# Graph attention and transformer layer: weight vectors by TensorE, single fp32 products, fp32 scores in four row groups

## The chip, the cores and the metric

The kernel runs on all 8 cores of one Trainium2 chip. Each core takes 8 of the 64 samples of the batch and all the weights; the cores do not talk to each other. The metric is the device time of the slowest core, in microseconds (us).

## The reference, cut to what matters

Each sample is 128 nodes by 256 features. The first layer is a graph attention with one head, the second a transformer layer with 8 heads of 32 features; both see the same 128 x 128 adjacency.

```python
def L0(h, W, a, beta, mask):                # graph attention
    h = einsum('bnc,cf->bnf', h, W)
    s1, s2 = h @ a[:F], h @ a[F:]
    e = leaky_relu(s1[:, :, None] + s2[:, None, :], 0.2) * mask
    att = softmax(e, axis=2)
    return elu(att @ h + beta * h)

def L1(x, ...):                             # transformer layer, adjacency as mask
    q, k, v = heads of x @ w_qkv
    attn = softmax(where(mask == 0, -inf, q @ k.T * 32 ** -0.5))
    o = (attn @ v) @ w_proj + b_proj
    return o + layernorm(o) * ln_gamma + ln_beta

h = maximum(layernorm(x), 0);  x = x + L0(h, ...)
h = maximum(layernorm(x), 0);  x = x + L1(h, ...)
```

## The kernel before

A core works on 8 units (u, one sample each) in 4 groups (g) of two. Every engine has its instructions in an order written out by hand, with semaphores between engines; an engine does nothing later in its list while an earlier one waits. TensorE works in fp32 accumulators of 8 banks.

*Setup.* SyncE issues all loads on one queue: x of group 0, two broadcasts of `a`, W, adjacency, beta, x of group 1, wq, the rest. VectorE forms W times a as two extra columns of `wx` (`gat_a_products`, L731, four custom reductions), ScalarE rounds `wx` to fp32r (`wx_hi`, L568), VectorE takes the rest (`wx_lo`, L736). All wait for `gat_loaded`, one semaphore over five loads.

*Graph stage, for each group.* VectorE statistics (L743, L747), GpSimd rstd by a power and the normalised z (L1044, L1050), four TensorE transposes (L253), ScalarE `h_hi` (L580), VectorE `h_lo` (L752), then the product with `wx` as three fp32r products (lo x hi, hi x lo, hi x hi, each over two halves: L246), ScalarE `hw` (L585), a transpose that spreads s2 over rows (L275), VectorE masked sum, leaky and maximum (L766, L771, L776), ScalarE exponential (`p0_exp`, L590), VectorE `beta_sum` and inverse (L780, L781), transpose of p (L281), VectorE adds beta times the identity (`p0_copy`, L788), product with h (`att0`, L288), ScalarE exponential (L599), VectorE minus 1 and ELU (L794, L800), GpSimd adds x (`middle_x`, L1065).

*Attention stage.* For each group: transposes of z (L253), q, k and v as three fp32r products each (12 matmuls of 256 columns each, L246). q and k are kept as fp16 high and low parts (L609, L613 on ScalarE, L752, L818 on VectorE). For group 0 they are spread over a zeroed block tile on VectorE and each score needs 3 matmuls of 512 columns (L343); for groups 1 to 3 twelve small DMAs per group stack high and low parts along the contraction (`stack_qk`), and each head needs one fp16 matmul of 96 rows (L348). For each unit and each half c of four heads: a mask product (L338) and scores into bank `att[c]`, maxima (L844), four exponentials with sums (`p_exp`, L628), four transposes (`p_turn`, L358), a copy (L637). Then `av` (8 products of 32 output rows each, L369), the inverse sums replicated on VectorE and turned (`inv_turn`, L378), `normalise` (L858), bias and projection (L388, L390), statistics (L863, L865), `centre`, `residual`, and the result on GpSimd (units 0 to 5) or VectorE (6, 7), and a store. `wq` is split as a whole: high part on ScalarE (L572), low part on GpSimd (L1033).

Of the kernel before, what the change touches and what calls it, by code (L numbers as in the profile page):

```python
# [5 lines left out]
ALU = mybir.AluOpType  # L13
# [4 lines left out]
F16 = mybir.dt.float16  # L18
# [9 lines left out]
def gat_transformer(nc, x, adj, gat_w, gat_a, gat_beta, w_qkv, w_proj, b_proj, ln_gamma, ln_beta, out):  # L28
# [12 lines left out]
    STACK = 3 * HD  # L41
    POOL_UNITS = 6
    assert N == P and C == 2 and NG == 4

    with ExitStack() as ctx:
# [16 lines left out]
        wx_hi = sb("wx_hi", [P, C, DS], F32R)  # L62
        wx_lo = sb("wx_lo", [P, C, DS], F32R)
# [4 lines left out]
        a_rows = sb("a_rows", [P, 2, D])  # L68
        a_scratch = sb("a_scratch", [P, 2, C, D])
        gbeta = sb("gbeta", [P, 1])  # L70

# [16 lines left out]
        rstd = [per_group(f"rstd{k}_", [P, PAIR]) for k in range(3)]  # L88
        z = per_group("z", [P, GW])
        h_hi = per_group("h_hi", [P, C, TOK], F32R)  # L90
        h_lo = per_group("h_lo", [P, C, TOK], F32R)
        hw = per_group("hw", [P, PAIR, DS])
        e0 = per_group("e0", [P, PAIR, N])
# [3 lines left out]
        beta_sum0 = per_group("beta_sum0_", [P, PAIR])  # L97
# [4 lines left out]

        qk = per_group("qk", [P, 4, C, TOK], F16)
        v = per_group("v", [P, PAIR, D])

        stack = [sb(f"stack{i}", [P, 2, HC, C, TOK], F16) for i in range(2)]

        k_spread = stack[0]
        neg_max = per_group("neg_max", [P, PAIR, H])
        p = [sb(f"p{u}", [P, H, N]) for u in range(2)]  # L110
        p_t = [sb(f"p_t{u}", [P, H, N]) for u in range(2)]
        sums = per_group("sums", [P, PAIR, H])
        inv_sum = per_group("inv_sum", [P, PAIR, H])
        inv_rep = per_group("inv_rep", [P, PAIR, H, HD])
        inv_t = per_group("inv_t", [P, PAIR, C * N])
        o_t = per_group("o_t", [P, PAIR, C * N])
        res = per_group("res", [P, GW])
        y = exp_h

        att = [ctx.enter_context(nc.psum_tensor(f"att{c}", [P, HC, N], F32)) for c in range(C)]
        att_t = [ctx.enter_context(nc.psum_tensor(f"att_t{c}", [P, HC, N], F32)) for c in range(C)]
        bk = [ctx.enter_context(nc.psum_tensor(f"bank{i}", [P, 512], F32)) for i in range(4)]

        Z0 = [bk[i][:, :] for i in (0, 3, 3, 0)]
        HW = [bk[i][:, :] for i in (1, 2, 0, 1, 1, 3, 0, 1)]
        P0 = [bk[i][:, :] for i in (2, 2, 3, 0)]
        ATT0 = [bk[i][:, :] for i in (2, 2, 2, 3)]
        Z1 = [bk[i][:, :] for i in (0, 2, 1, 0)]
        Q = [bk[i][:, :] for i in (1, 2, 2, 2)]  # L130
        K = [bk[i][:, :] for i in (3, 0, 1, 0)]
        V = [bk[i][:, :] for i in (1, 0, 3, 3)]
        AV = [bk[i][:, :] for i in (3, 2, 2, 0, 0, 0, 0, 0)]
        INV = [bk[i][:, :] for i in (2, 1, 3, 1, 3, 3, 1, 2)]
        PROJ = [bk[i][:, :] for i in (1, 0, 2, 1, 2, 3, 1, 3)]

        x_loaded = [sem(f"x_loaded{g}") for g in range(NG)]
        gat_loaded, wq_loaded, late_loaded = sem("gat_loaded"), sem("wq_loaded"), sem("late_loaded")
        out_stored = sem("out_stored")  # L140
        warm_ready, pool_const, ident_cleared = sem("warm_ready"), sem("pool_const"), sem("ident_cleared")
        pick_steps = sem("pick_steps")
        w_steps, wx_hi_ready = sem("w_steps"), sem("wx_hi_ready")
        wx_ready, w_hi_ready, w_ready = sem("wx_ready"), sem("w_hi_ready"), sem("w_ready")
        mask_ready = sem("mask_ready")
# [28 lines left out]

        def broadcast(ap, n):
            return ap.rearrange("(a n) -> a n", a=1).broadcast_to([P, n])

        def flat(tile):
            return tile[:, :, :].rearrange("p c t -> p (c t)")

        block = ctx.enter_context(nc.Block())

        GAT_LOADS, LATE_LOADS = 16 * 5, 16 * 4

        @block.sync
        def _(sp):
# [977 lines left out]
```

## Time and profile before

| what | before |
|---|---|
| median of 3 runs | 99.32 us (99.29 to 100.59) |
| profiled execution, span of its slowest core | 98.4 us |
| spans of the 8 cores | 94.2 to 98.4 us |
| TensorE busy | 81.2 us (83%) |
| VectorE busy | 72.1 us (73%) |
| ScalarE busy | 57.6 us (59%) |
| GpSimd busy | 47.9 us (49%) |

Busy time is a union of intervals: matmuls overlap in the pipeline, so a group's mean duration times its count is more than its busy time. What one more matmul costs is read from how long a stretch of them takes in the chain that ended last.
### The profile page before, as it was taken

Reading aid. Unit: us, or ns where it says so; the run is one execution under the profiler, and the core shown is the slowest. Engines: PE = TensorE matmul, PEld = TensorE weight load, DVE = VectorE, ACT = ScalarE, POOL = GpSimd, SP = SyncE. Lnnn points to the kernel's source line nnn. Section 1 sums busy time; section 2 is a strip of 40 time slices with the busy share of each in tenths; the row PEclk is TensorE's granted clock in tenths of the full one; section 3 lists DMA queues with packets and bytes.
Section 4 is the critical chain, followed back from the end, with each engine's and each line's share of the span. In section 5 each row is a group of like instructions: output and inputs, shape, how many; then the busy total and the mean of one; then the engine's idle time right before and its main releaser. Section 6 shows DMA issues by size and latency. Waiting matters only on the chain.

```text
span 98.4 us, 1944 instructions; the slowest of 8 cores (94.2 to 98.4 us)
## 1 busy us (share of the span) xinstructions
PE 81.2 (83%) x609; PEld 62.0 (63%) x609; DVE 72.1 (73%) x187; ACT 57.6 (59%) x208; POOL 47.9 (49%) x91
## 2 busy tenths in 40 slices
PE   5967009993595989989999999999999999999720
PEld 1313009772494936889788898976778777677400
DVE  4700696589969998999996936368879586779781
ACT  5000137552083455635479989989989989976100
POOL 6180057999005383944975800000329884727930
PEclk9999955699759999999999999999999999999998
DMA  1488994000000000000014424433443103010131
GB/s 21 120 155 284 294 211 127 0 0 0 0 0 0 10 0 0 3 0 3 0 38 103 103 57 106 106 86 81 107 107 87 53 3 105 2 53 3 57 109 53
DMA packets 6854, 6.52 MB, mean 66 GB/s; under 512 B 1051, under 2 KB 6588, under 8 KB 6844
## 3 DMA queue, kind: packets, MB, share of 16 engines
q1 hardware_dynamic: 6844, 6.39, 24.8%
q8 instruction: 5, 0.08, 0.4%
q14 instruction: 5, 0.04, 0.2%
HBM read 2.98 MB, written 1.05 MB: 41 GB/s over the span
## 4 chain that ended last, share of the span: by engine, by line
PE 59%; DVE 17%; DMA 9%; ACT 6%; SPq 3%; issue 2%; POOLq 1%; POOL 0%; DVEq 0%
PE bank L246 17%; DMA xs<-in_x_dram 9%; PE bank L390 9%; PE att_t L358 8%; DVE beta_sum L780 5%; PE bank L369 5%; PE att L338 4%; PE bank L288 4%; PE att L348 3%; PE att L343 3%; DVE h_lo L752 3%; PE bank L388 3%; ACT p L590 2%; PE bank L253 2%; PE bank L378 2%
## 5 line engine op out<-in xcount | busy, mean ns | idle before, releaser
L628 ACT ACTIVATE p<-att,neg_max 128x128 f32<-128x128 f32 x64 | 22.8, 381 | 1.2 <-DVE neg_max L844 1.2
L1038 POOL TENSOR_TENSOR var_eps<-moments,eps 128x2 f32<-128x2 f32 (+1 forms) x16 | 3.5, 220 | 38.1 <-DVE moments L865 21.1
L844 DVE TENSOR_REDUCE neg_max<-att 128x4 f32<-128x512 f32 x16 | 10.9, 684 | 4.7 <-PE att L348 4.6
L628 ACT ACTIVATION_READ_ACCUMULATOR p<-att,neg_max 128x1 f32 x64 | 14.1, 220 | 0.0
L246 PE MATMUL bank<-wx_hi,h_lo 128*128 128x258 f32 x16 | 6.0, 376 | 6.5 <-DVE h_lo L752 6.3
L396 PE MATMUL att<-warm 128*128 128x512 bf16 x29 | 9.8, 476 | 1.2 <-DVE warm L890 1.2
L1044 POOL TENSOR_TENSOR rstd<-var_eps,minus_half 128x2 f32<-128x2 f32 (+1 forms) x16 | 10.4, 651 | 0.6
L637 ACT ACTIVATE p_t<-att_t 128x512 f32<-128x512 f32 x16 | 9.7, 615 | 1.6 <-PE att_t L358 1.1
L358 PE MATMUL att_t<-ident,p 128*128 128x128 f32 x64 | 9.7, 277 | 0.0
L246 PE MATMUL bank<-h_hi,wq_lo 128*128 128x256 f32 x32 | 9.7, 302 | 0.0
L390 PE MATMUL bank<-wp,o_t 128*128 128x256 f32 x32 | 9.0, 405 | 0.0
L246 PE MATMUL bank<-h_lo,wq_hi 128*128 128x256 f32 x32 | 9.0, 282 | 0.0
L246 PE MATMUL bank<-h_hi,wq_hi 128*128 128x256 f32 x32 | 9.0, 282 | 0.0
L246 PEld LDWEIGHTS bank<-wx_hi,h_lo 128*128 128x128 f32 x16 | 3.9, 246 | 7.7 <-DVE h_lo L752 7.7
L1065 POOL TENSOR_TENSOR x<-x,xs 128x512 f32<-128x512 f32 x4 | 5.1, 1276 | 6.2 <-DVE x L800 6.2
L599 ACT ACTIVATE exp_h<-bank,inv_sum 128x256 f32<-128x256 f32 x8 | 3.4, 471 | 7.9 <-PE bank L288 7.9
L358 PEld LDWEIGHTS att_t<-ident,p 128*128 128x128 f32 x64 | 7.0, 141 | 1.2 <-issue 1.0
L288 PE MATMUL bank<-hw,p_t 128*128 128x256 f32 x16 | 5.0, 444 | 3.0 <-DVE p_t L788 3.0
L396 PEld LDWEIGHTS att<-warm 128*128 128x128 bf16 x29 | 3.5, 123 | 5.2 <-issue 3.0
L253 PE MATMUL bank<-ident,z 128*128 128x128 f32 x32 | 5.8, 311 | 1.0 <-POOL z L1050 1.0
L568 ACT ACTIVATE wx_hi<-wx 128x516 fp32r<-128x516 f32 x1 | 0.6, 632 | 9.9 <-DVE wx L731 9.9
L246 PEld LDWEIGHTS bank<-h_hi,wq_lo 128*128 128x128 f32 x32 | 6.1, 191 | 0.5 <-issue 0.3
(93 smaller groups left out, 234.6 us busy)
## 6 DMA issues: line engine op xcount, KB each, us to landing
stack<-qk SPq DMA_DIRECT2D x36, 64.0 KB, 2.0
xs<-in_x_dram SPq DMA_DIRECT2D x4, 256.0 KB, 9.4
out_dram<-exp_h SPq DMA_DIRECT2D x8, 128.0 KB, 1.7
wq<-in_L_gnn_w_qkv_dram SPq DMA_DIRECT2D x1, 768.0 KB, 10.6
a_rows<-in_L_gnn_a_dram SPq DMA_DIRECT2D x2, 128.0 KB, 5.5
wx<-in_L_gnn_W_dram SPq DMA_DIRECT2D x1, 256.0 KB, 5.9
wp<-in_L_gnn_w_proj_dram SPq DMA_DIRECT2D x1, 256.0 KB
lnb<-in_L_gnn_ln_beta_dram SPq DMA_DIRECT2D x1, 128.0 KB
```

The costliest lines, as they stand in the source:

```text
L246: mm = pe.matmul(dst, lhs(i, c), rhs(j, c), start=(n == 0), stop=(n == 3 * C - 1))
L253: mm = pe.transpose(dst[:, c * TOK + b * N:c * TOK + (b + 1) * N], z[g][:, b * D + c * P:b * D + (c + 1) * P], ident[:, :])
L288: mm = pe.matmul(ATT0[g][:, b * D:(b + 1) * D], p0_t[g][:, b, :], hw[g][:, b, 0:D], start=True, stop=True)
L358: mm = pe.transpose(att_t[c][:, h, :], p[u % 2][:, c * HC + h, :], ident[:, :])
L369: mm = pe.matmul(AV[u][h * HD:(h + 1) * HD, c * N:(c + 1) * N], v[g][:, b, hh * HD:(hh + 1) * HD], p_t[u % 2][:, hh, :], start=True, stop= ...
L390: mm = pe.matmul(PROJ[u][:, 0:D], o_t[g][:, b, c * N:(c + 1) * N], wp[:, c, :], start=False, stop=(c == C - 1))
L396: pe.matmul(att[0][:, :, :].rearrange("p h n -> p (h n)"), warm[:, 0:P], warm[:, :], start=True, stop=True)
L628: ins = act.activation(p[u % 2][:, hh, :], att[c][:, h, :], ACT.Exp, bias=neg_max[g][:, b, hh:hh + 1], accum_out=sums[g][:, b, hh:hh + 1])
L637: act.activation(p_t[u % 2][:, c * HC:(c + 1) * HC, :], att_t[c][:, :, :], ACT.Copy).then_inc(p_t_ready, 1)
L844: dve.tensor_reduce(neg_max[g][:, b, c * HC:(c + 1) * HC], att[c][:, :, :], AX_X, ALU.max, negate=True).then_inc(max_ready, 1)
L1044: pool.tensor_tensor(rstd[k][g][:, cols], var_eps[k][g][:, cols], minus_half[:, cols], ALU.pow).then_inc(rstd_ready[k], 1)
L1065: pool.tensor_tensor(x1[g][:, :], x1[g][:, :], xs[g][:, :], ALU.add).then_inc(x1_ready, 1)
```

## The change

The arithmetic is rewritten in places and all orders are new.

- Loads: x of group 0 in two halves and then all other x on SyncE's queue, wq behind them; W, adjacency and beta are issued by ScalarE, `a` by GpSimd as four rows of 128 (no broadcast).
- W times a: W is turned (4 transposes), `a` is turned, 4 matmuls of 2 columns make the two columns of `wx`, with ScalarE copies between.
- Graph product: 2 fp32 matmuls of 258 columns for each unit in place of 6 fp32r ones; `h_lo`, `wx_hi`, `wx_lo` are gone. Units 0 and 1 are centred on VectorE and scaled by rstd in the copy of hw.
- p is scaled and has beta times the identity added before its transpose (`p0_scale`), so the copy of the transpose goes to ScalarE; `beta_sum` is gone. ELU, minus 1 (folded into ln_beta) and the addition of x are two VectorE operations (`fold`, `middle_x`).
- Scores: q and k stay fp32; a unit's mask goes to four banks (256 columns each), and each head is one fp32 matmul of 32 rows in the row group where its q and k lie. The stack DMAs, the block tile, `q_low`, `k_low` and the spreads are gone; k is copied by VectorE. All 8 units use banks 2, 3, 6 and 7; `mask_product(u + 1)` waits until all eight exponentials of unit u are done. p and p_t have 4 buffers.
- The last two units take rstd by a square root on ScalarE and a reciprocal on VectorE.

```diff
-            for k in range(2):
-                a_k = gat_a[k * D:(k + 1) * D, :].rearrange("d a -> (d a)")
-                sp.dma_start(a_rows[:, k, :], broadcast(a_k, D)).then_inc(gat_loaded, 16)
-            sp.dma_start(wx[:, :, 0:D], gat_w.rearrange("(c p) f -> p c f", p=P)).then_inc(gat_loaded, 16)
+            act.dma_start(wx[:, :, 0:D], gat_w.rearrange("(c p) f -> p c f", p=P)).then_inc(w_loaded, 16)
...
+            def w_turn():
...
+                for f in range(C):
+                    for c in range(C):
+                        mm = pe.transpose(banks[:, WT, f * D + c * P:f * D + (c + 1) * P], wx[:, c, f * P:(f + 1) * P], ident[:, :])
+                mm.then_inc(w_turned, 1)
...
+            def wa_product():
...
+                for c in range(C):
+                    for f in range(C):
+                        mm = pe.matmul(banks[:, WA, 8 + 2 * c:10 + 2 * c], wt[:, f, c * P:(c + 1) * P],
+                                       a_t[:, :].rearrange("p (k f) -> p f k", f=C)[:, f, :], start=(f == 0), stop=(f == C - 1))
...
+            def gat_product(u):
...
+                for c in range(C):
+                    mm = pe.matmul(banks[:, HW[u], 0:DS], h0[u // PAIR][:, u % PAIR, c, :], wx[:, c, :], start=(c == 0), stop=(c == C - 1))
...
+            def mask_product(u):
...
+                for r in range(HC):
+                    pe.matmul(banks[:, S[u][r], 0:C * N], ident_bf[:, :], mask_add[:, :].unsqueeze(1).broadcast_to([P, C, N]),
+                              start=True, stop=False, skip_group_check=True)
...
+            def scores(u):
...
+                for c in range(C):
+                    for r in range(HC):
+                        mm = pe.matmul(banks[:, S[u][r], c * N:(c + 1) * N], q[g][r * HD:(r + 1) * HD, c, tok],
+                                       k[g][r * HD:(r + 1) * HD, c, tok], start=False, stop=True, skip_group_check=True)
+                mm.then_inc(scores_done, 1)
...
+                dve.scalar_tensor_tensor(out=p0[g][:, b, :], in0=p0[g][:, b, :], scalar=inv_sum0[g][:, b:b + 1], in1=beta_ident[:, :],
+                                         op0=ALU.mult, op1=ALU.add).then_inc(p0_scaled, 1)
...
+                dve.scalar_tensor_tensor(out=unit(x1, u, n), in0=banks[:, ATT0[u], (u % PAIR) * D:(u % PAIR + n) * D], scalar=0.0,
+                                         in1=unit(exp_h, u, n), op0=ALU.max, op1=ALU.add).then_inc(x1_ready, n)
```

TensorE's new order in the attention stage, without its other waits: `z1_turn(0), mask_product(0), p0_turn(6, 2), att0(4, 2), k(0), q(0), att0(6, 2), scores(0), z1_turn(1), bias_product(0), v(0), q(1), z1_turn(2)`; then, each line after the exponentials of the unit before:

```text
mask 1, scores 1, k 1, v 1, z1 3, v 2
mask 2, inv_turn 0, scores 2, q 2, q 3, v 3
mask 3, scores 3, inv_turn 1, inv_turn 2, k 2, k 3, p_turn 0 (both halves)
mask 4, scores 4, p_turn 1, av 0, p_turn 2, proj 0
mask 5, scores 5, inv_turn 3, inv_turn 4, av 1, av 2, bias 1, p_turn 3, proj 1, p_turn 4 (first half)
mask 6, scores 6, p_turn 4 (second half), inv_turn 5, av 3, p_turn 5, av 4, bias 2, proj 2, p_turn 6 (first half)
mask 7, scores 7, inv_turn 6, av 5, p_turn 6, bias 3, proj 3, bias 4, proj 4, p_turn 7, av 6, proj 5, ..., av 7, proj 7
```

In ScalarE's order the copy of the first half of p_turn 1 stands before the exponentials of unit 4, and that of the second half of p_turn 4 before those of unit 6. In GpSimd's order `wq_low` and the additions of ln_beta for units 0 and 1 stand before the rstd and z of the attention stage's first group.

## Rows read from the trace of the kernel before

**Rows 1.** Stretches of 5 us: length, busy us of each engine, clock share, DMA

```profile
15.00:20.00 5.00, 4.93 (x22) 3.98 (x21) 3.26 (x12) 2.92 (x5) 4.13 (x11) 0.59 0.17 53
...
50.00:55.00 5.00, 5.00 (x37) 4.16 (x36) 4.16 (x11) 4.52 (x20) 2.93 (x5) 1.00 0.38 91
```

**Rows 2.** Chain that ended last, in order of time: start us, us, what

```profile
3.64 8.58 DMA xs<-in_x_dram
...
14.64 2.95 PE bank L246 x12
...
21.75 2.99 DVE beta_sum L780
...
29.72 1.33 DVE beta_sum L780
```

**Rows 3.** Timeline, first 40 us: start us, us, engine, line, out<-in

```profile
2.19 0.43 SPq L195 DMA_DIRECT2D wx<-in_L_gnn_W_dram  x1
...
3.96 0.75 DVE L743 BATCH_NORM_STATS2 stats<-xs 128x6 f32<-128x256 f32 x2 [0.69 <-DMA xs<-in_x_dram]
...
10.45 0.42 DVE L731 CUSTOM_DVE_ANT_0 a_scratch<-wx,a_rows 128x256 f32<-128x256 f32 x1 [5.45 <-DMA gbeta<-in_L_gnn_beta_dram]
...
11.95 0.63 ACT L568 ACTIVATE wx_hi<-wx 128x516 fp32r<-128x516 f32 x1 [9.94 <-DVE wx L731]
...
21.12 3.59 POOL L1033 TENSOR_TENSOR wq_lo<-wq,wq_hi 128x1536 fp32r<-128x1536 f32 x1
...
38.35 0.36 PE L246 MATMUL bank<-h_hi,wq_lo 128*128 128x256 f32 x1
```

**Rows 4.** Chain that ended last, pieces of the attention stage

```profile
49.70 0.65 PE att L343 x3
...
50.35 2.87 PE bank L246 x24
...
73.63 1.48 PE bank L246 x12
...
81.46 0.57 PE bank L369 x16
...
82.04 0.58 PE att_t L358 x4
...
82.62 0.22 PE att L338
...
82.84 0.23 PE att L348 x4
...
83.06 0.22 PE bank L378 x2
...
83.29 0.44 PE att_t L358 x4
...
83.72 0.31 PE bank L388
...
84.03 1.06 PE bank L390 x4
```

**Rows 5.** Timeline, ScalarE, two neighbouring exponentials of one group

```profile
80.33 0.36 ACT L628 ACTIVATE p<-att,neg_max 128x128 f32<-128x128 f32 x1
...
80.67 0.36 ACT L628 ACTIVATE p<-att,neg_max 128x128 f32<-128x128 f32 x1
```

**Rows 6.** Groups of instructions by line and shape: busy us, mean ns, idle before

```profile
L844 DVE TENSOR_REDUCE neg_max<-att 128x4 f32<-128x512 f32 x16 | 10.9, 684 | 4.7 <-PE att L348 4.6
...
L1050 POOL TENSOR_SCALAR z<-x,neg_mean,rstd 128x256 f32<-128x256 f32 x8 | 4.8, 608 | 0.4
...
L585 ACT ACTIVATE hw<-bank 128x258 f32<-128x258 f32 x8 | 2.9, 381 | 3.5 <-PE bank L246 3.4
...
L580 ACT ACTIVATE h_hi<-bank 128x512 fp32r<-128x512 f32 x4 | 2.4, 593 | 1.2 <-PE bank L253 1.2
```

**Rows 7.** Timeline, VectorE, after the last projection

```profile
94.14 0.43 DVE L863 BATCH_NORM_STATS2 stats<-bank 128x6 f32<-128x256 f32 x1 [0.23 <-PE bank L390]
```

More of the change, by code:

```diff
@@ L101, in gat_transformer @@
         x1 = per_group("x1_", [P, GW])
-        qk = per_group("qk", [P, 4, C, TOK], F16)
+        q = per_group("q", [P, C, TOK])
+        k = per_group("k", [P, C, TOK])
         v = per_group("v", [P, PAIR, D])
[L106 to L112, printed above, removed]
@@ L237, in _ @@
+            for u in range(B):
+                store(u)
             sp.wait_ge(out_stored, 16 * B)
@@ new lines, in p0_turn, with att0 @@
+            def p0_turn(u, n):
+                pe.wait_ge(p0_scaled, u + n)
+                for b in range(u % PAIR, u % PAIR + n):
+                    mm = pe.transpose(banks[:, P0[u], b * N:(b + 1) * N], p0[u // PAIR][:, b, :], ident[:, :])
+                mm.then_inc(p0_turned, n)
+            def att0(u, n):
+                pe.wait_ge(p0_t_ready, u + n)
+                for b in range(u % PAIR, u % PAIR + n):
+                    mm = pe.matmul(banks[:, ATT0[u], b * D:(b + 1) * D], p0_t[u // PAIR][:, b, :], hw[u // PAIR][:, b, 0:D],
+                                   start=True, stop=True)
+                mm.then_inc(att0_done, n)
@@ new lines, in _ @@
+            a_t_copy()
+            wt_copy()
+            h0_copy(0, 1)
+            h0_copy(1, 1)
+            wa_copy()
+            hw_copy(0)
+            hw_copy(1)
+            h0_copy(2, 2)
+            p0_exp(0)
+            wq_high()
+            hw_copy(2)
+            p0_t_copy(0, 1)
+            p0_exp(1)
+            h0_copy(4, 2)
+            hw_copy(3)
+            h_exp(0, 1)
+            bias_high()
+            h0_copy(6, 2)
+            p0_t_copy(1, 1)
+            hw_copy(4)
@@ L664, in _ @@
+            hw_copy(5)
+            h_exp(1, 1)
+            p0_exp(2)
+            hw_copy(6)
+            p0_exp(3)
+            hw_copy(7)
+            p0_exp(4)
+            p0_exp(5)
+            p0_t_copy(2, 2)
+            p0_exp(6)
+            p0_exp(7)
+            h_exp(2, 2)
+            p0_t_copy(4, 2)
             h1_high(0)
-            h_exp(2)
-            q_high(0)
-            p0_exp(3)
-            k_high(0)
+            p0_t_copy(6, 2)
+            h_exp(4, 2)
+            q_copy(0)
@@ L820, in spread @@
[L820 to L833 removed]
+                dve.scalar_tensor_tensor(out=flat(h_lo[g]), in0=banks[:, Z1[g], :], scalar=0.0, in1=flat(h_hi[g]).bitcast(F32),
+                                         op0=ALU.max, op1=ALU.subtract).then_inc(h1_lo_ready, 1)
@@ L928, in _ @@
[L928 to L946 removed]
+            moments_of(0, 2)
+            moments_of(0, 3)
@@ L959, in _ @@
             maxima(2, 1)
-            q_low(3)
+            inverse(2)
+            inverse_rep(2)
             maxima(3, 0)
+            maxima(3, 1)
+            k_copy(2)
+            k_copy(3)
+            inverse(3)
+            inverse_rep(3)
+            maxima(4, 0)
+            maxima(4, 1)
             normalise(0)
-            k_low(3)
-            maxima(3, 1)
-            inverse(2)
+            residual(0)
             stats_2(0)
-            normalise(1)
-            centre(0)
-            maxima(4, 0)
```

1314 lines of the change are left out of this document (655 added, 659 removed).

## Prediction, on record before the result

> **What bounds the kernel now.** I read the busy time in stretches of 5 us first. From 45 us to 90 us TensorE is busy in all of every stretch (one of nine stands in [rows 1]) at full clock, while before that it is not: between 15 and 20 us it is busy but at 0.59 of its clock, and other stretches have gaps. So there are two regimes. From the first q product, at 38.35 us [rows 3], to the last projection, whose end releases VectorE at 94.14 us [rows 7], TensorE's queue sets the time: 55.8 us. Ahead of it a chain of dependent small steps sets the time, and TensorE is only one link. The chain that ended last says which steps [rows 2]: a DMA until 12.2 us, products at low clock from 14.64 us, and two tiny VectorE operations (`beta_sum`, two elements a partition) that take 2.99 and 1.33 us. The first of these ends at 24.74 us, just as GpSimd's `wq_lo` (21.12 + 3.59 = 24.71 us, [rows 3]) ends: it waited for GpSimd's operation. After the last projection 98.4 - 94.1 = 4.3 us of statistics, result and store are left. The timeline of the start shows that x of group 0 is there at 3.96 us, but W times a starts at 10.45 us, when the last of five loads has landed, and `wx_hi` at 11.95 us [rows 3].
>
> The sum is 38.35 + 55.8 + 4.3 = 98.4 us; the median of the runs, 99.32 us, is 0.9 us above this span, and I add those 0.9 us to every span below.
>
> **Part 1, the front: first graph product at 8.3 us in place of 14.64.** W is now issued at the very start, beside x, and not at 2.19 us behind x and two broadcasts. The 256 KB of x of group 0 took about 3.2 us from issue to its first reader [rows 3]; two such loads together I give 4.5 us. Thirteen warming matmuls of 512 columns, 0.43 us each at the 1.2 GHz level and half that at 2.4 GHz, hold TensorE's list until about 6.3 us, so the load is hidden behind them by 1.8 us; if that cover is gone (W at 8 us), every microsecond beyond counts. Then: four transposes 0.44 [rows 4], copy of 512 columns 0.6 [rows 6], four tiny products and a copy of 4 elements, nowhere in the trace, between 0.3 us (as two small operations) and 1.0 us (as two full ones), taken as 0.9 with the hand-overs, 2.0 us in all: 8.3 us. Gain 6.3 us.
>
> **Part 2, the graph stage: 18.4 us from the first product to the first k product, in place of 23.7.** Before: 38.35 - 14.64 = 23.7 us. It loses the two stalls on the chain (4.3 us), `h_lo`, and GpSimd's addition of x. It does not get the whole of that, because three queues are filled. ScalarE's is the longest: 8 copies of hw 3.0 us, 8 exponentials at 0.4 each 3.2 (0.34 and a little for the hand-over, [rows 5]), three 512-column copies 1.8 [rows 6], five copies of turned p (new, 128 or 256 columns, priced like hw, 0.38) 1.9, three ELU exponentials 1.5, the round of wq (1536 columns, three such copies less their fixed part) 1.5, bias 0.4, the next h_hi 0.6: 13.9 us, an estimate that takes the shapes not shown from the nearest shown. `wq_high` stands ahead of `hw_copy(2)`, `p0_t_copy(0)` and `p0_exp(1)`; wq lands no earlier than about 12 us, so ScalarE waits about 0.5 us there. The first exponential cannot begin before two products, a transpose and three VectorE steps are through, and each pair is a ring of ScalarE, VectorE, TensorE: I add 4.5 us of such waits with the 0.5, in all 18.4 us. GpSimd lies just inside this: its last z comes at about 15 us, after three pairs of rstd and z behind the loads of 8 us; z takes 1.2 us a pair [rows 6], and I take rstd and the two ln_beta additions at 1.2 each. With `wq_lo` 3.6 in between, z of group 0 is there at 15 + 3.6 + 3.6 = 22.2 us at the earliest. TensorE carries 8 fp32 products of 4 passes; two such products of 256 columns take 1.06 us as in the projection [rows 4], so 8.5 us against 8 x 0.72 before (half a 1.48 us v product, [rows 4]): 2.7 us more work, in gaps of the ring as long as the clock is high. k begins at 8.3 + 18.4 = 26.7 us.
>
> **Part 3, TensorE's queue from there.** Before, by the prices of [rows 4]: last graph product 1.1; three z turns 1.3; q, k, v 4 x (2.87 + 1.48) = 17.4; masks 16 x 0.22 = 3.5; fp16 scores 12 x 0.23 = 2.8 and 4 x 0.65 = 2.6; turns of p 16 x 0.44 = 7.0; 0.14 more after each `av` = 1.1; turned sums 1.8; `av` 8 x 0.57 = 4.6; bias 2.5; projections 8.5. That is 54.2 us, and 1.6 us of waits and warming make 55.8: the prices hold.
>
> After, all stays but the masks (four of 256 columns cost what two of 512 do, one of them before k) and the scores. Their price is the open one. A unit has 8 products of 32 rows, 128 weights' columns and 128 moving columns, in two passes, so 16 instructions. Lower bound: `av`, the same count in four column groups, 0.57 us [rows 4]; its weights have only 32 columns. 
>
> The 0.14 us is what the Trainium skill, in "TensorEngine Tiling (Array Packing)", Key Properties, calls a drain when the tiling mode changes, a rule against this change, which changes the mode twice more a unit; the trace agrees in the 0.58. The same section lets different tiles load weights and multiply in parallel; that alone would make the scores 0.57 us, which is the first rival.
>
> Sum: 54.2 - 5.4 + 8.8 - 0.4 = 57.2 us. Removed at no gain: 36 stack DMAs, `q_low`, `k_low`, the spreads; TensorE never waited long for them.
>
> Does the single set of score banks bind? The ring of a unit is mask 0.44, scores 1.1, first maxima 0.68 [rows 6], 8 exponentials at a pitch of 0.34 [rows 5] = 2.75, hand-overs 0.2: 5.2 us, seven times 36 us, below 57. TensorE needs 3.6 us of other work in each turn of it. By its new order it has 4.1, 4.8, 4.4, 4.2, 3.5, 4.3 and 4.0 us. Only unit 4 is short, and units 4 and 6 start their exponentials late, because a copy of a p turn that TensorE does after the scores stands ahead of them. I take 0.9 us for these and 0.6 for the last `normalise`, which nothing covers: 57.2 + 1.5 = 58.7.
>
> **Sum.** 26.7 + 58.7 + 4.3 (the end has the same steps; the square root runs beside `centre`) = 89.7 us of span, 90.6 us of time: front -6.3, graph stage -5.3, attention stage +2.9.
>
> **Rivals.**
> - *Row groups overlap in full*, loads too. For: `av` at 0.036 us an instruction. Against: its weights are a quarter as wide. 8 x 0.53 less: 86.4 us. Chance 0.18.
> - *The ring of score banks binds.* VectorE has graph work of later groups between maxima, ScalarE has copies; 1 us more in each of 7 turns: 97.6 us. Chance 0.11.
> - *The graph stage stays a chain at low clock.* For: 0.59 of the clock at 15 to 20 us. Half of the 8.5 us of fp32 products at half clock adds 4.2: 94.8 us. Chance 0.14.
> - *W or wq lands late*, and the front gains only 2 us: 94.9 us. Chance 0.04.
> - *Row groups do not overlap* (the other side): 2.5 + 0.3 against 1.1 is 1.7 us more a unit in TensorE's queue and in the ring, 13.6 us: 104 us. It decides from (99.3 - 90.6) / 8 = 1.1 us more a unit, scores at 2.2 us. Against: the four `av` groups. Chance 0.06.
> - *Both stages shorter than worked out* (ScalarE's waits 2 us, full overlap): 84 us. Chance 0.04.
> - The forecast, 90.6 us: the remaining 0.43, from 88 to 93.5 us.
>
> **How the numbers follow.** The likeliest is 90.6. The range leaves out 84 us and 104 us and half of the ring's case: 85.5 to 97.5. A measurement of this kernel tells about 2% from no change, that is 97.3 to 101.3. Faster: all but the serial groups and half of the ring's case, 0.88; same 0.06; slower 0.06.
>
> **What would show it.** First graph product near 8.3 us; no VectorE operation that ends with `wq_lo`; the first k product near 27 us; `scores` of a unit at 1.1 us (0.57 and 2.5 are the rivals); TensorE busy in all stretches behind 30 us with gaps ahead of masks 5 and 6 only; 4.3 us after the last projection. The prediction is wrong if TensorE waits before most masks, if the clock is low behind 10 us, or if the graph stage takes over 21 us.

## The result and the profile after

The changed kernel takes 94.59 us (median of four, 93.81 to 95.36) beside 99.72 us of the kernel before on the same chip: ratio 0.943, 95% interval 0.936 to 0.951. It is faster by 5.7%, where 8.8% was forecast. Some executions of these kernels are slower, with a lower granted clock on some cores: medians are over all runs, ratios and their intervals are of the undisturbed ones. The profiled execution took 94.7 us, with spans of 89.0 to 92.9 us on the eight cores; the slowest is core 4 (before, core 1), and all rows below are its rows unless they say otherwise.

The busy line of the page, and the stretches of 5 us that answer to [rows 1] (with one more; columns as there):

```profile
PE 79.0 (85%) x679; PEld 60.9 (66%) x679; DVE 59.1 (64%) x162; ACT 58.6 (63%) x213; POOL 42.6 (46%) x89
```

```profile
15.00:20.00 5.00, 4.36 (x19) 3.22 (x18) 1.25 (x5) 2.91 (x7) 5.00 (x9) 0.66 0.01 5
20.00:25.00 5.00, 4.11 (x23) 2.96 (x21) 4.53 (x9) 3.34 (x11) 3.70 (x3) 1.00 0.00 0
25.00:30.00 5.00, 3.62 (x17) 2.26 (x16) 4.83 (x19) 3.18 (x12) 1.76 (x4) 1.00 0.03 7
...
50.00:55.00 5.00, 5.00 (x48) 4.64 (x40) 1.79 (x4) 4.04 (x19) 0.00 (x0) 1.00 0.00 0
```

The two regimes are still there. At 50 us TensorE is full, and VectorE and GpSimd have far less to do than in [rows 1]. From 15 to 20 us TensorE is at 0.66 of its clock, and VectorE, busy for 1.25 us of the five, mostly waits. GpSimd is the engine that is full there. From 20 us on it is VectorE.

The chain that ended last, which answers to [rows 2] in its first part and to [rows 4] in its second:

```profile
1.64 9.50 DMA xs<-in_x_dram
11.16 0.75 DVE stats L750 x2
...
17.07 2.60 PE banks L248 x8
...
20.83 1.68 DVE p L801
...
22.51 0.75 DVE exp_h L806
...
43.29 0.66 PE banks L327 x16
43.95 3.04 PE banks L282 x24
...
62.25 2.90 ACT p L625 x16
65.20 0.61 PE banks L318 x4
...
71.79 0.59 PE banks L334 x4
...
76.14 0.44 PE banks L334 x4
...
82.38 0.57 PE banks L351 x16
...
83.27 1.06 PE banks L366 x4
...
88.84 0.42 DVE stats L760
```

`beta_sum` (L780 before) is off the chain. A load of x is still on it, now that of group 1, which lands only at 11.14 us, and there is a new VectorE step of 1.68 us, `p0_scale` (L801). The scores of a unit (L327 x16) are 0.66 us. The timeline, which answers to [rows 3] (start, length, engine, line, out<-in, and in brackets the idle time ahead with what ended it):

```profile
5.88 0.19 PE L220 MATMUL banks<-ident,a_rows 4*128 4x4 f32 x1 [0.69 <-DMA a_rows<-in_L_gnn_a_dram]
...
6.88 0.60 PE L214 MATMUL banks<-ident,wx 128*128 128x128 f32 x4
...
8.17 1.05 PE L227 MATMUL banks<-a_t,wt 128*128 128x2 f32 x8 [0.25 <-ACT wt L557]
...
9.72 1.91 PE L248 MATMUL banks<-wx,h 128*128 128x258 f32 x8
...
16.26 1.47 ACT L569 ACTIVATE wq_hi<-wq 128x1536 fp32r<-128x1536 f32 x1
...
16.65 2.29 POOL L1090 TENSOR_SCALAR z<-xs,neg_mean,rstd 128x256 f32<-128x256 f32 x4
16.66 0.34 DVE L801 SCALAR_TENSOR_TENSOR p<-p,inv_sum,beta_ident 128x128 f32<-128x128 f32 x1
...
18.92 3.44 POOL L1075 TENSOR_TENSOR wq_lo<-wq,wq_hi 128x1536 fp32r<-128x1536 f32 x1
...
20.83 1.68 DVE L801 SCALAR_TENSOR_TENSOR p<-p,inv_sum,beta_ident 128x128 f32<-128x128 f32 x1
...
22.31 0.66 POOL L1071 TENSOR_TENSOR lnb<-lnb,minus_one 128x256 f32<-128x256 f32 x1
22.43 0.83 DVE L806 SCALAR_TENSOR_TENSOR exp_h<-exp_h,xs 128x256 f32<-128x256 f32 x1
...
23.74 0.42 DVE L811 SCALAR_TENSOR_TENSOR x<-banks,exp_h 128x256 f32<-128x256 f32 x1
...
33.43 0.39 PE L282 MATMUL banks<-h_hi,wq_lo 128*128 128x256 f32 x1
...
65.20 0.61 PE L318 MATMUL banks<-mask_add,ident_bf 128*128 128x256 bf16 x4 [0.58 <-ACT p L625]
```

The reader is to see three things. The first graph product starts at 9.72 us, 4.9 us earlier than before. From it to the first product of q and k are 33.43 - 9.72 = 23.7 us, exactly as many as before (38.35 - 14.64). And the same VectorE instruction, L801 on 128x128 elements, takes 0.34 us at 16.66 and 1.68 us at 20.83: the second begins inside GpSimd's `wq_low` (18.92 + 3.44 = 22.36 us) and ends 0.15 us after it. The step behind it, `fold` (L806), takes 0.83 us, beside GpSimd's addition to ln_beta (L1071, until 22.97 us), and 0.38 at 25.84 us, when GpSimd reads nothing.

From the first k product to the end of the last projection are 55.4 us (88.84 - 33.43; before 55.8), the tail behind it is 4.1 us (before 4.3). So on the slowest core the gain is almost wholly the front. On the others it is not: by medians over the eight cores the first graph product moved from 13.35 to 9.95 us and the first k product from 36.5 to 31.9, and a core's own graph stage went from 23.5 to 20.9 us. It is as long as before only on core 4, where x of group 1 came last. The attention stage is 55.4 us on all.

One tie holds the graph stage together. GpSimd turns x of group 1 and of the two groups behind it into z and has `wq_low` next in its list: on seven of the eight cores it did not wait for the high part of wq at all, on core 2 for 0.19 us. x of unit 0 then starts 1.38 us after the end of `wq_low` on every core, and the first k product 9.7 us behind that (10.7 on core 1). In that time it is VectorE that is full: 4.83 of the five us from 25 to 30 on core 4.

**Theory and rivals.** The question is where the graph stage's 5.3 us went. The theory: VectorE's new operations with both inputs in SBUF wait for GpSimd's long `wq_low`. The rivals: fp32 products at low clock, as the prediction's third rival had it; the late load of x; the order of TensorE's list. A second question is why the scores cost 0.66 us and not 1.1.

### The profile page after: what moved, and what is told of

It reads as the page before. It is cut to its first block, busy times and chain, and to the rows that moved or that the text cites. A ratio compares the mean times of both kernels' runs of the same rounds, so it can differ in the third digit from the quotient of the medians.

```text
span 92.9 us, 2038 instructions; the slowest of 8 cores (89.0 to 92.9 us)
## 1 busy us (share of the span) xinstructions
PE 79.0 (85%) x679; PEld 60.9 (66%) x679; DVE 59.1 (64%) x162; ACT 58.6 (63%) x213; POOL 42.6 (46%) x89
## 3 DMA queue, kind: packets, MB, share of 16 engines
q1 hardware_dynamic: 3132, 3.44, 12.0%
HBM read 2.72 MB, written 1.05 MB: 41 GB/s over the span
## 4 chain that ended last, share of the span: by engine, by line
PE 56%; DVE 19%; DMA 10%; issue 5%; ACT 5%; POOL 1%; SPq 1%; DVEq 0%; ACTq 0%; POOLq 0%
PE banks L282 16%; DMA xs<-in_x_dram 10%; PE banks L334 7%; PE banks L366 7%; PE banks L327 6%; PE banks L351 4%; PE banks L318 4%; ACT p L625 3%; DVE exp_h L806 3%; PE banks L248 3%; DVE p L801 3%; PE banks L360 2%; PE banks L340 2%; DVE x L811 2%; DVE e L777 2%
## 5 line engine op out<-in xcount | busy, mean ns | idle before, releaser
L625 ACT ACTIVATE p<-banks,neg_max 128x128 f32<-128x128 f32 x64 | 22.5, 386 | 1.9 <-DVE neg_max L832 1.9
L625 ACT ACTIVATION_READ_ACCUMULATOR p<-banks,neg_max 128x1 f32 x64 | 14.5, 227 | 0.0
L832 DVE TENSOR_REDUCE neg_max<-banks 128x4 f32<-128x512 f32 x16 | 10.3, 685 | 3.8 <-PE banks L327 3.8
L633 ACT ACTIVATE p_t<-banks 128x512 f32<-128x512 f32 x16 | 9.0, 634 | 2.6 <-PE banks L334 2.5
L1084 POOL TENSOR_TENSOR rstd<-var_eps,minus_half 128x1 f32<-128x1 f32 (+1 forms) x15 | 9.6, 638 | 1.0 <-POOL neg_mean L1082 0.3
L282 PE MATMUL banks<-h_hi,wq_lo 128*128 128x256 f32 x32 | 9.4, 294 | 0.0
L334 PE MATMUL banks<-ident,p 128*128 128x128 f32 x64 | 9.1, 278 | 0.0
L282 PE MATMUL banks<-h_lo,wq_hi 128*128 128x256 f32 x32 | 9.0, 282 | 0.0
L282 PE MATMUL banks<-h_hi,wq_hi 128*128 128x256 f32 x32 | 9.0, 281 | 0.0
L248 PE MATMUL banks<-wx,h 128*128 128x258 f32 x32 | 8.9, 417 | 0.0
L327 PE MATMUL banks<-k,q 32*128 32x128 f32 x128 | 5.8, 296 | 0.0
```

Source lines behind the costliest of these rows:

```text
L248: mm = pe.matmul(banks[:, HW[u], 0:DS], h0[u // PAIR][:, u % PAIR, c, :], wx[:, c, :], start=(c == 0), stop=(c == C - 1))
L282: mm = pe.matmul(dst, lhs(i, c), rhs(j, c), start=(n == 0), stop=(n == 3 * C - 1))
L327: mm = pe.matmul(banks[:, S[u][r], c * N:(c + 1) * N], q[g][r * HD:(r + 1) * HD, c, tok], k[g][r * HD:(r + 1) * HD, c, tok], start=False, ...
L334: mm = pe.transpose(banks[:, PT[u][j], i * N:(i + 1) * N], p[u % NBUF][:, j * HC + i, :], ident[:, :])
L625: ins = act.activation(p[u % NBUF][:, pos, :], banks[:, S[u][r], c * N:(c + 1) * N], ACT.Exp, bias=neg_max[g][:, b, r, c:c + 1], accum_out ...
L633: act.activation(p_t[u % NBUF][:, j * HC:(j + 1) * HC, :].rearrange("p h n -> p (h n)"), banks[:, PT[u][j], :], ACT.Copy).then_inc(p_t_rea ...
```

## Experiments on the graph stage

The first four ran on one chip. Of each core I give the start of its first k product, as a median over the eight; the changed kernel has 31.9 us there, from 29.5 to 33.4.

**Load wq later.** The load queue waits for x of group 1 before it issues wq.

```
+            sp.wait_ge(x_loaded[2], 16)
             sp.dma_start(wq[:, :, :], w_qkv.rearrange("(c p) f -> p c f", p=P)).then_inc(wq_loaded, 16)
```

> SyncE issues the load of wq only when x of group 1 has landed; nothing else changes. Theory of the loads (x of group 1 lands at 11.2 us because it shares the DMA engines with 768 KB of wq, and all units behind unit 1 start from it): x of group 1 lands near 8 us, the first k product moves from 33.4 us to about 30.5 us, the time falls by 2 to 3 us (ratio to after near 0.975); wq lands later, and ScalarE has slack for it until 16.3 us. Theory of the port (GpSimd's low part of wq holds up VectorE): the start of that low part is what counts, so the gain is below 1 us. Theory of the clock (TensorE at half clock behind a gap): the gap gets shorter, gain 1 to 2 us.

92.67 us, ratio 0.923 (0.914 to 0.933). x of group 1 came at 6.5 to 8.1 us in place of 7.1 to 11.2, and the first k product at a median of 30.2 us, the last core's at 31.8 in place of 33.4. So the late x is a cause: `wq_low`, which had started at 18.9 us on the last core, starts at 17.3, and the first k product follows it by the same 14.5 us. There is a limit to it: `wq_low` now waits 0.3 to 2.4 us for the high part of wq on every core. And `p0_scale` of unit 1 still took 2.1 to 2.5 us.

**Another order on TensorE.** The turns of the second pair's scores before the turn of z.

```
             s2_turn(0)
-            z0_turn(2, 2)
             s2_turn(1)
+            z0_turn(2, 2)
```

> TensorE turns s2 of unit 1 ahead of the z of group 1 and not behind it. If the order of the list is what delays the graph stage, unit 1's maximum comes 3 us earlier (12.5 in place of 15.5 us), its exponential stands ahead of the split of wq no more than before, and the time falls by 1 to 2 us. Theory of the loads: nothing behind group 1 can begin earlier, ScalarE's list still has the copy of group 1's h ahead of both exponentials, so under 0.5 us. Theory of the port: p0_scale of unit 1 (1.7 us, stalled) stays where it is, since ScalarE's exponential of unit 1 stays behind hw_copy of unit 2: no gain.

93.69 us, 0.928 (0.911 to 0.945); first k product 31.9 us as a median, from 30.7 to 32.6. Its interval overlaps the changed kernel's 0.936 to 0.951: no clear gain.

**wq_low in six pieces.** The same subtraction in instructions of 256 columns.

```
-                pool.tensor_tensor(flat(wq_lo), flat(wq), flat(wq_hi).bitcast(F32), ALU.subtract).then_inc(w_ready, 1)
+                for c in range(C):
+                    for j in range(3):
+                        cols = slice(j * D, (j + 1) * D)
+                        ins = pool.tensor_tensor(wq_lo[:, c, cols], wq[:, c, cols], wq_hi[:, c, cols].bitcast(F32), ALU.subtract)
+                ins.then_inc(w_ready, 1)
```

> GpSimd makes the low part of wq in six instructions of 256 columns in place of one of 1536. Theory of the port: VectorE's p0_scale of unit 1 (1.68 us on core 4, 2.7 us on others, ending with the one long instruction) falls to under 0.9 us, fold of unit 0 starts about 1 to 2 us earlier, and the time falls by 1 to 1.5 us; GpSimd's total grows by some 0.5 us. Theory of the loads or of the clock: p0_scale may get shorter, but the first k product does not move by over 0.5 us.

91.51 us (91.33 to 91.87), 0.912 (0.904 to 0.919). Its timeline on the slowest core, core 3:

```profile
15.35 0.34 DVE L801 SCALAR_TENSOR_TENSOR p<-p,inv_sum,beta_ident 128x128 f32<-128x128 f32 x1
...
17.08 4.57 POOL L1078 TENSOR_TENSOR wq_lo<-wq,wq_hi 128x256 fp32r<-128x256 f32 x6
...
18.15 0.48 DVE L801 SCALAR_TENSOR_TENSOR p<-p,inv_sum,beta_ident 128x128 f32<-128x128 f32 x1
...
18.98 0.53 DVE L806 SCALAR_TENSOR_TENSOR exp_h<-exp_h,xs 128x256 f32<-128x256 f32 x1 [0.34 <-ACT exp_h L603]
...
20.40 0.42 DVE L811 SCALAR_TENSOR_TENSOR x<-banks,exp_h 128x256 f32<-128x256 f32 x1
```

GpSimd now needs 4.57 us for what took 3.44, and the kernel is faster all the same: `p0_scale` is 0.48 us inside the split operation in place of 1.68, `fold` 0.53 in place of 0.83 (0.72 to 0.86 on the other seven cores, so hardly less), and x of unit 0 is done (20.40 + 0.42) while GpSimd is still at it. On the eight cores `p0_scale` of unit 1 took 0.35 to 0.94 us in place of 1.7 to 3.0, and the first k product came at 28.4 to 30.1 us. The tie to the end of `wq_low` is gone: x of unit 0 starts 3.3 us behind its start on six cores and 4.0 on two, in place of 4.8 on all. That is 0.8 to 1.5 us, as expected.

The time fell by more: the ratio is 0.912 in place of 0.943, which is 3.1 us. In the profiled execution the other 1.8 us of the last core's first k product (30.05 in place of 33.43) lie ahead of `wq_low`, which starts at 17.1 us at the latest in place of 18.9; there x of group 1 had landed by 9.2 us on all cores and not by 11.2. No run shows that the pieces are what brought x earlier.

**Warming matmuls in the wait.** Ten bf16 matmuls of 512 columns where TensorE waits for z, and two taken out later.

```
             s2_turn(0)
+            keep_warm(7, 10)
             z0_turn(2, 2)
             s2_turn(1)
-            pe.wait_ge(h0_ready, 4)
-            keep_warm(2, 2)
```

> Ten warming matmuls go into TensorE's gap ahead of the z of group 1, and the two that stand behind it, in front of the product of unit 2 (1.04 us at the low clock), are gone. Theory of the clock: the granted clock between 15 and 20 us goes from 0.66 to 1.0, the products of units 2 and 3 take 1.9 us in place of 2.8 us and begin 1 us earlier, the first k product moves by 1.5 to 2 us, and so does the time. Theories of the loads and of the port: the products are earlier, but the first k product moves by under 0.7 us, because VectorE's and ScalarE's lists or the stall behind the low part of wq set it.

94.59 us, 0.942 (0.933 to 0.951). The stretches of 5 us of its slowest core, core 7, and its `wq_low`:

```profile
10.00:15.00 5.00, 4.58 (x27) 3.36 (x26) 3.31 (x15) 2.04 (x6) 4.29 (x12) 1.00 0.74 253
15.00:20.00 5.00, 4.36 (x27) 3.31 (x25) 1.27 (x6) 3.16 (x8) 3.10 (x6) 1.00 0.02 8
```

```profile
19.09 3.44 POOL L1074 TENSOR_TENSOR wq_lo<-wq,wq_hi 128x1536 fp32r<-128x1536 f32 x1 [1.90 <-ACT wq_hi L568]
```

The clock at 15 to 20 us went from 0.66 to 1.00, and the time and ratio are those of the changed kernel, with the first k product at 31.7 us. Alone this run does not clear the clock, since the ten matmuls have a price of their own: z is turned behind them, the high part of wq behind that, and `wq_low` waits 1.90 us for it. It is the trace of the changed kernel that does: on its slowest core TensorE was at 0.66 of its clock while GpSimd worked without a gap from 12.28 us, when the statistics of group 1 were there, to the end of `wq_low`, which so waited for nothing that TensorE did. Behind `wq_low` the first k product comes after the same 11.1 us in both.

**Half of the graph product** (only one of its two halves of the contraction; so the output is another).

```
-                for c in range(C):
-                    mm = pe.matmul(banks[:, HW[u], 0:DS], h0[u // PAIR][:, u % PAIR, c, :], wx[:, c, :], start=(c == 0), stop=(c == C - 1))
+                for c in range(1):
+                    mm = pe.matmul(banks[:, HW[u], 0:DS], h0[u // PAIR][:, u % PAIR, c, :], wx[:, c, :], start=True, stop=True)
```

> The graph product takes only the first half of the 256 features (one fp32 matmul of 258 columns a unit in place of two), which leaves half of the product out; all else is as in the changed kernel. Prices the fp32 passes where they stand: 8 x 0.53 us less TensorE work in the graph stage at full clock, 0.9 us less for units 2 and 3 at the low clock. If TensorE's work is what takes the graph stage's time, the first k product comes 3 us earlier and the time falls by 3 us. If loads and the port do, only the products that stand between the x of group 1 and hw of unit 2 count (about 0.7 us) and the time falls by under 1.2 us.

94.31 us, 0.948 (0.935 to 0.960), first k product 31.4 us as a median. The time is that of the changed kernel, but two things have to be kept apart. On cores 0, 3 and 7 the first k product comes 9.7 us behind x of unit 0, exactly as with the whole products: there half of TensorE's fp32 work gives nothing. On the other five the granted clock was low behind 20 us (core 5: 0.66 from 25 to 35 us, core 4: 0.57 and 0.50 from 20 to 30), and the same way takes 10.1 to 11.9 us. So at full clock the products are not what the graph stage waits for. A low clock behind 20 us goes with up to 2.2 us more. In the changed kernel core 1, at 0.72 from 20 to 25 us, has 10.7 for this way; the slowest core, at 1.00 there, does not pay it.

**The split in the kernel before.** The prediction had read `beta_sum`'s stall [rows 2]; this is the test in the kernel where it stands. The edit is that of the six pieces.

> The kernel before the change, with GpSimd's low part of wq in six instructions of 256 columns. Theory of the port: the first beta_sum (2.99 us, ending with the long GpSimd instruction) falls to under 1 us, everything behind it in the graph stage comes about 2 us earlier, and the time falls by 1.5 to 2.5 us (ratio 0.98). If the stall of beta_sum had another cause, it stays near 3 us and the time does not move.

96.66 us, 0.971 (0.961 to 0.982). The chain that ended last and VectorE's instructions of that line (least, median and greatest ns):

```profile
22.30 0.55 DVE beta_sum L780
```

```profile
L780 DVE TENSOR_SCALAR beta_sum<-sum,gbeta x4: 220/384/1112, 22.3 to 38.0; 128x2 f32<-128x2 f32 x4
```

2.99 us of [rows 2] are 0.55 here, the longest on that core is 1.11, and the first q product moved from a median of 36.5 us to 33.6. x of unit 0 now starts 4.0 to 5.9 us behind the start of `wq_low`, in place of 6.9 to 8.3: here the trace accounts for the whole gain. One edit to one GpSimd instruction is worth 2.9% in this kernel and 0.912 / 0.943 = 0.967, or 3.3%, in the changed one: it is the same stall, and the change had carried it over to another VectorE instruction.

The profile before could have told this. On three of its cores it was not `beta_sum` that waited. Core 3, timeline:

```profile
18.03 3.44 POOL L1033 TENSOR_TENSOR wq_lo<-wq,wq_hi 128x1536 fp32r<-128x1536 f32 x1
...
18.20 3.55 DVE L838 TENSOR_TENSOR bias_parts<-bias_rows,bias_parts 1x256 fp32r<-1x256 f32 x1
...
21.78 0.23 DVE L780 TENSOR_SCALAR beta_sum<-sum,gbeta 128x2 f32<-128x2 f32 x1
```

There `bias_low` (L838), a subtraction in one partition that takes 0.45 to 0.58 us on five other cores, took 3.55 us, and `beta_sum` behind it 0.23.

## Experiments on the scores

**All heads in one row group** (q and k from rows 0 to 31 for every head; so the output is another).

```
-                        mm = pe.matmul(banks[:, S[u][r], c * N:(c + 1) * N], q[g][r * HD:(r + 1) * HD, c, tok],
-                                       k[g][r * HD:(r + 1) * HD, c, tok], start=False, stop=True, skip_group_check=True)
+                        mm = pe.matmul(banks[:, S[u][r], c * N:(c + 1) * N], q[g][0:HD, c, tok],
+                                       k[g][0:HD, c, tok], start=False, stop=True, skip_group_check=True)
```

> All eight score products of a unit take rows 0 to 31 of q and k, so they all lie in one row group of TensorE; three heads in four get another head's scores, counts, shapes and banks stay. If the 0.66 us of a unit's scores in the changed kernel is the work of four row groups at once, the same 16 instructions now take 16 x 0.16 = 2.5 us: 1.9 us a unit more, in TensorE's queue and in the ring of the score banks, and the time rises by 13 to 15 us. If it is the cost of 16 short instructions in any group, the time does not move and 0.66 stays.

105.09 us, 1.058 (1.052 to 1.065). Two of its eight pieces of scores on the chain that ended last, all of one length:

```profile
44.40 1.98 PE banks L327 x16
...
72.23 1.98 PE banks L327 x16
```

Sixteen instructions of the same shapes take 1.98 us in one group of rows and 0.66 in four: three times. Eight units by 1.32 are 10.6 us, and the kernel is 105.09 - 0.943 x 99.59 = 11.2 us slower than the changed one. So the row groups do run at once, and the kernel's time follows their price in full.

**Order of the instructions.** One row group's two products in sequence in place of one of each group in turn.

```
-                for c in range(C):
-                    for r in range(HC):
+                for r in range(HC):
+                    for c in range(C):
```

> The eight score products of a unit are issued with the two of one row group behind each other (r outside, c inside) and not with neighbours in different row groups. The changed kernel takes 0.66 us for the 16 instructions. If that price comes from neighbours in different row groups running at once, the new order costs more: pairs of one group follow one another (each instruction 0.16 us, and up to two at once), 1.1 to 1.4 us a unit, so 4 to 6 us more of TensorE's queue and time up by 3 to 5 us. If TensorE looks far enough ahead to bring the groups together, or the price is that of 16 short instructions at any order, it stays at 0.66 us and the time does not change.

95.16 us (93.44 to 95.39), beside 93.81 to 95.36 of the changed kernel: not told apart. Scores of a unit on the chain, the same for all units on all cores:

```profile
43.62 0.68 PE banks L327 x16
```

0.68 against 0.66 us: neighbours in the list need not be in different groups for them to overlap.

## Experiments with several edits

**The three edits together**: wq later, the other order, six pieces.

> Joins three edits: wq's load issued behind the landing of x of group 1, s2 of unit 1 turned ahead of the z of group 1, low part of wq in six pieces. If loads and port are separate terms, their gains add: the first k product at about 28 us and a ratio of 0.89 to before (e3 alone 0.912). If the later wq now sets VectorE's and ScalarE's order (wq_high waits, and all behind it in ScalarE's list), no better than e3 alone, 0.91.

93.74 us (92.25 to 94.99), 0.930 (0.912 to 0.948). The first k product came early, at a median of 29.3 us, but not earlier than with the pieces alone (29.3), so the gains do not add there. That each edit takes time out of the same wait would explain it; it was not tried by itself. On three cores the first graph product came only at 11.35 to 11.62 us, which led to the front.

What these cores do there shows in the changed kernel as well. Its core 3, timeline:

```profile
6.32 0.24 PE L220 MATMUL banks<-ident,a_rows 4*128 4x4 f32 x1 [1.11 <-DMA a_rows<-in_L_gnn_a_dram]
6.49 1.89 PE L371 MATMUL banks<-warm 128*128 128x512 bf16 x4
...
8.17 1.06 PE L214 MATMUL banks<-ident,wx 128*128 128x128 f32 x4
...
11.46 1.91 PE L248 MATMUL banks<-wx,h 128*128 128x258 f32 x8
```

TensorE turns the 2 KB of `a` ahead of W, and they land later than W. Behind the 1.11 us of waiting four warming matmuls take 1.89 us and the four transposes of W 1.06. On core 4, behind a wait of 0.69, the transposes take 0.60, and the same four matmuls:

```profile
6.01 1.04 PE L371 MATMUL banks<-warm 128*128 128x512 bf16 x4
```

That is what the lower of the two clock levels would give, but the granted clock of the stretch reads 1.00 on both cores, so a fall of the clock is read from the durations alone. The length of the wait does not decide it: core 6 waited 1.57 us and took 0.60 for the transposes.

**`a` by ScalarE's queue**, with the pieces.

```
+            act.dma_start(a_rows[:, :], gat_a.rearrange("(r p) o -> r (p o)", p=P)).then_inc(a_loaded, 16)
...
-            pool.dma_start(a_rows[:, :], gat_a.rearrange("(r p) o -> r (p o)", p=P)).then_inc(a_loaded, 16)
```

> On top of the low part of wq in six pieces, ScalarE issues the load of the four rows of a (behind W) and not GpSimd. In the changed kernel TensorE waits 0.3 to 1.6 us for them, and on the cores where the clock is low behind that gap the first graph product begins at 11.5 and not at 9.7 us. If this gap matters, the a rows are there before the nine warming matmuls end (5.1 us), the first graph product is at 8.7 to 9.2 us on all cores, and the time falls 0.7 to 1.5 us below that of the pieces alone (0.912 of before): 0.90. If x of group 1 (9 to 11 us) bounds the stage, the first product comes earlier and the first k product does not: 0.91.

94.07 us (92.84 to 94.72), 0.943 (0.935 to 0.950). The first graph product came at 8.8 to 9.9 us on all cores, as was meant, and still the time is that of the changed kernel: the first k product has a median of 29.7 us but on one core comes at 33.4. There x of the next groups landed at 11.2 us. The slowest core was another one.

**The same with the second pair's turns first.**

> The same, and s2 of unit 1 turned ahead of the z of group 1. If unit 1's chain (exponential, p0_scale, att0, x) is what starts the attention stage once the stall behind GpSimd is gone, another 0.5 to 1 us: 0.89 of before. If its exponential is held by ScalarE's list (copy of group 1's h, split of wq), no further gain: as the run before it.

93.45 us (92.63 to 94.99), 0.940 (0.934 to 0.946). First graph product 8.5 to 9.9 us, first k product 28.4 to 31.3. No gain over the one before it.

**`a` turned last**, with the pieces; its load stays on GpSimd's queue.

```
-            a_turn()
             keep_warm(1, 4)
             w_turn()
             z0_turn(0, 1)
             z0_turn(1, 1)
+            a_turn()
             wa_product()
...
-            a_t_copy()
             wt_copy()
             h0_copy(0, 1)
+            a_t_copy()
             h0_copy(1, 1)
             wa_copy()
```

> On top of the low part of wq in six pieces, TensorE turns the four rows of a behind W and both z of group 0 and no longer between its warming matmuls, so it has no gap of 0.3 to 1.6 us there while it waits for that load. Theory: the gap costs the front its length, and on the cores whose clock was low behind it 1.7 us more. Then the first graph product begins at 8.7 to 9.3 us on all cores (with the pieces alone 9.2 to 11.5), W's transposes take 0.6 us on all cores and not 1.06 on some, and the slowest core gains 1 to 1.5 us: time at 0.90 of before if the pieces stand at 0.912. Rival: the stage behind starts from the x of group 1 (6.5 to 9 us) and ScalarE's list, as in the run with a issued by ScalarE, so the first product comes earlier, the first k product does not, and the ratio is that of the pieces alone, 0.91 to 0.94.

91.73 us (six of seven from 91.5 to 91.8), 0.921 (0.912 to 0.931). First graph product at 8.7 to 9.9 us, the transposes of W 0.60 us on all eight cores, first k product at 28.2 to 30.2 us, spans 87.7 to 89.7 us. Its core 3, the number of the core shown above:

```profile
6.05 0.60 PE L214 MATMUL banks<-ident,wx 128*128 128x128 f32 x4
...
7.04 0.22 PE L220 MATMUL banks<-ident,a_rows 4*128 4x4 f32 x1
...
9.29 1.91 PE L248 MATMUL banks<-wx,h 128*128 128x258 f32 x8
```

The wait is gone, and the first product comes at 9.29 us in place of 11.46. This version and the one with the pieces alone beat both kernels: their intervals end at 0.931 and 0.919, the changed kernel's begins at 0.936. Their own intervals overlap, so which of the two is the faster stays open. The two runs with `a` on ScalarE's queue were on another chip; how much of their distance is the chip's and how much the queue's was not tried. Of the five versions with the pieces the ratios run from 0.912 to 0.943, so the 3.1 us of the first are not a gain to count on; the 0.8 to 1.5 us between `wq_low` and x of unit 0 are there in all five, but for core 6 in the two runs with `a` on ScalarE's queue.

## Why the prediction was right or wrong

The direction and the range held (94.59 us in 85.5 to 97.5); the size did not: 5.1 us of gain on that chip against 8.7 forecast. In its own terms, for the slowest core: front +1.4, graph stage +5.3, TensorE's queue 55.4 against 58.7 or -3.3, tail -0.2, time outside the span 1.8 against 0.9 or +0.9. That is +4.1 us on 90.6, and 94.7 was the time of the profiled run.

- **Front: mechanism right, size off.** 9.72 us against 8.3. W issued at the start did come forward. The term of 0.9 us for four tiny products and a copy was mis-sized: there are eight instructions of L227, 1.05 us by themselves, and 1.55 us from their start to the first graph product. The transposes of W and their copy add 0.25. The rest is the wait for `a`, which the prediction did not have at all: it asked how W's 256 KB are covered, and not the 2 KB that TensorE's list puts ahead of W.
- **Graph stage: the step that failed.** The forecast took the two stalls of `beta_sum` off and put nothing back: "It loses the two stalls on the chain (4.3 us)". The second, of 1.33 us, ended with GpSimd's addition of x (before, L1065, 29.76 + 1.27 = 31.03 us), and went with it. The failure is the first. The forecast had read the cause rightly, that VectorE waited for GpSimd's operation, but took it for a property of `beta_sum` and not of whatever VectorE has in its queue at that time. `p0_scale` reads two operands from SBUF, and took the place; on the slowest core it and `fold` lose 1.34 + 0.45 = 1.8 us. The sign that the prediction named against itself, a VectorE operation that ends with `wq_lo`, is what the trace shows. The Trainium skill has the rule, in "SBUF — State Buffer", Who interferes with whom: a VectorE instruction with two SBUF inputs contends with a GpSimd instruction that reads SBUF, for a pair of ports that is an exclusive lock, and the order of issue decides who waits. The trace agrees (1.68 us in place of 0.34, ending 0.15 us after GpSimd), and so do both kernels in which only the pieces were tried, which shorten the instruction that holds and not the work.
- **Which list is the longest: wrong as well.** The forecast let ScalarE's list set the stage and GpSimd's lie "just inside". On the slowest core GpSimd's sets it until 22.36 us and VectorE's from there, and the error of the first k product, 33.43 against 26.7 us, adds up along them: x lands 3.1 us late, GpSimd needs 7.8 us from there to `wq_low` and not 7, `wq_low` takes 0.2 us less than forecast, and from its end to the first k product are 11.1 us and not 8.1. The stall and VectorE's full list lie in the last term; how it divides between them no run shows.
- **The loads: x of group 1 was taken at 8 us** and lands there or later on seven cores, on the slowest at 11.14. It starts GpSimd's list to z, to `wq_low` and so to the stall, and is 3.1 of the 6.7 us in the sum above. That the profile before had an x landing at 12.2 us on its slowest core [rows 2] was a row to take it from. Loading wq later gave back 1.6 us of them at the first k product of the last core, and 2% of the time (0.923 against 0.943).
- **The rival of low clock: right number, wrong cause.** It said 94.8 us, and 0.66 of the clock at 15 to 20 us is just what it expected. A forecast that rested on it would have looked confirmed. The trace shows that it is not on the path, as GpSimd's list has no gap in that stretch, and cores 0, 3 and 7 of the run with half products agree.
- **Scores: the first rival's price was right.** 0.66 us, near the lower bound of 0.57, with whatever a change of mode costs ahead of them inside, and 0.15 us behind them (0.59 for a turn of p at 71.79 us, 0.44 at 76.14), as forecast. That is 0.81 against 1.1, or 8 x 0.29 = 2.3 of the 3.3 us. The estimate that a load of 128 weights' columns does not overlap was the mis-sized term. The rival of no overlap is excluded by the 1.98 us; its own price of 2.5 was high.
- **The ring of score banks: right.** One gap, of 0.58 us, ahead of mask 5, as the timeline shows at 65.20. A gap ahead of mask 6 did not come.
- **What the gain hid.** The scores brought almost nothing against before (55.4 us against 55.8): the fp16 scores and their stack DMAs cost TensorE hardly more than what replaced them. The prediction had forecast a loss of 2.9 us here, made of the 1.1, and it was a gain of 0.4: these 3.3 us hid more than half of the graph stage's 5.3, and by that luck the total stayed inside the range.

## What to carry to other kernels

A stall that is read off a trace belongs to the pair of operations that meet, not to the line that shows it. When the waiting line is removed, ask which operation of that engine comes next to the long one; look at the other cores, where another line may be the one that waits; and cut the long one in pieces before moving anything else, which here took up to 1.5 us off the path for an edit that makes GpSimd itself slower by 1.1. Ask too which list is full behind the stall, since it sets what is left. On eight cores take the latest landing of a load, not that of the core at hand, and look for the smallest operand on the path as well as for the largest.

## What the runs showed of the hardware

- The size of the waiting instruction does not protect it. A `TENSOR_SCALAR` of two elements a partition, with one tensor and one scalar from SBUF, took 2.99 us in [rows 2] and 0.55 with `wq_low` in pieces; a `TENSOR_TENSOR` in one partition took 3.55 us (before, core 3) and 0.67.
- Sixteen fp32 instructions of 32 rows, with 128 columns of weights, take 0.66 us in four row groups (0.68 in the other order) and 1.98 in one: a factor of three, not four. A fixed part of 0.22 us in both, for the change of mode ahead of them, would make it four (1.98 - 0.22 = 4 x 0.44); no run separates it.
- Eight fp32 instructions that move two columns take 1.05 us, 0.13 each; sixteen that move 128 columns in one row group take 1.98, 0.12 each. So between these two it is the number of instructions that costs, not what they move.
- The same 256 KB of x, issued alike on every core, reach their first reader at 7.1 to 11.2 us.
